# Shared stage: first chunk in halves, masks a round ahead, a negated product on VectorE, early register load

**Profiler page.** One profiled execution on the slowest core, in us unless ns is written; L12 is line 12 of the kernel. 1 busy time (PEld: TensorE's weight loads), 2 busy tenths in 40 slices (PEclk: granted clock), 3 DMA queues, 4 the chain that ended last, 5 costly groups with the idle time before them and its releaser, 6 DMA issues.

```text
span 296.9 us, 6098 instructions
## 1 busy us (share of the span) xinstructions
PE 256.9 (87%) x1566; PEld 203.8 (69%) x1566; DVE 201.9 (68%) x833; ACT 157.0 (53%) x441; POOL 149.1 (50%) x226
## 2 busy tenths in 40 slices
PE   7898999876692969899979959959899999999992
PEld 2456777762331525579969847837899999999992
DVE  3999997761999886799896725845455555555550
ACT  2688889424873625467653612302356565565641
POOL 6937774474000001141877672550047777677777
PEclk9999999999598697999997986997999999999999
DMA  7999732121100000000221220142514535444330
GB/s 199 315 342 398 263 72 55 35 60 41 55 0 0 1 2 0 0 2 3 72 72 38 71 78 32 45 122 78 142 15 66 65 58 70 59 65 57 42 35 4
DMA packets 35688, 23.23 MB, mean 78 GB/s; under 512 B 8400, under 2 KB 32976, under 8 KB 35536
## 3 DMA queue, kind: packets, MB, share of 16 engines
q1 hardware_dynamic: 28020, 18.25, 21.5%
q0 software_dynamic: 6496, 4.24, 10.4%
q10 hardware_dynamic: 1140, 0.36, 0.6%
HBM read 14.60 MB, written 8.57 MB: 78 GB/s over the span
## 4 chain that ended last, share of the span: by engine, by line
PE 45%; DVE 26%; issue 13%; POOL 11%; another core or an unknown queue 1%; DMA 1%; ACT 1%; SPq 1%; POOLq 0%; DVEq 0%; ACTq 0%
POOL out L1514 8%; PE bank L1129 6%; PE bank L1030 5%; PE bank L1032 5%; PE bank L1031 5%; PE bank L1459 5%; DVE bn L170 4%; PE bank L985 3%; DVE R L835 2%; PE bank L1467 2%; PE bank L1048 2%; DVE xn L191 2%; DVE junk L882 2%; DVE nl L832 1%; PE bank L491 1%
## 5 line engine op out<-in xcount | busy, mean ns | idle before, releaser
L1514 POOL DMA_INDIRECT out<-loan,xs x38 | 58.6, 1541 | 38.6 <-DVE loan L1507 20.6
L183 POOL TENSOR_TENSOR rstds<-ve,half 128x4 f32<-128x4 f32 x24 | 25.0, 1043 | 41.3 <-DVE ve L181 31.2
L1120 POOL DMA_INDIRECT routed<-pay,pos_i x32 | 32.2, 1006 | 19.9 <-ACT loan L1152 8.0
L1459 PE MATMUL bank<-w_sb,h_ffn 128*128 (+1 forms) x228 | 31.8, 276 | 1.4 <-ACT h_ffn L1489 1.4
L1498 DVE TENSOR_TENSOR loan<-bank,loan 128x352 f32<-128x352 f32 x38 | 19.9, 525 | 17.4 <-ACT loan L1478 17.4
L1459 PEld LDWEIGHTS bank<-w_sb,h_ffn 128*128 128x128 f32 (+1 forms) x228 | 28.4, 191 | 2.6 <-issue 1.9
L1152 ACT ACTIVATE loan<-bank 128x512 f32<-128x512 f32 (+1 forms) x24 | 14.0, 593 | 29.6 <-PE bank L1032 11.7
L1030 PE MATMUL bank<-w_hi,xs_hi 128*128 x76 | 27.8, 365 | 0.8 <-DVE xr L1258 0.8
L1228 ACT CAST xs_hi<-bank 128x128 fp32r<-128x128 f32 x38 | 10.1, 266 | 31.9 <-PE bank L1459 28.7
L1232 DVE TENSOR_TENSOR xs_lo<-bank,xs_hi 128x128 fp32r<-128x128 f32 x38 | 11.0, 291 | 21.9 <-ACT xs_hi L1228 19.6
L1031 PE MATMUL bank<-w_lo,xs_hi 128*128 x76 | 24.6, 324 | 0.0
(11 more groups left out here) (273 smaller groups left out, 694.3 us busy)
## 6 DMA issues: line engine op xcount, KB each, us to landing
xs<-routed SPq DMA_DIRECT2D x38, 65.0 KB
w_sb<-in_w SPq DMA_DIRECT2D x7, 352.0 KB, 7.5
xr<-in_x SPq DMA_DIRECT2D x8, 256.0 KB, 5.4
cn<-in_ctx SPq DMA_DIRECT2D x8, 256.0 KB, 6.0
cT<-in_ctxT SPq DMA_DIRECT2D x8, 256.0 KB, 6.0
out<-xr SPq DMA_DIRECT2D x8, 256.0 KB
w_sb<-in_w SPq DMA_DIRECT2D x8, 192.0 KB, 9.9
dist<-d SPq DMA_DIRECT2D x7, 128.0 KB, 2.0
```

The costliest lines, as they stand in the source:

```text
L183: return pool_done(pool.tensor_tensor(rstds[:, k, s], ve[:, k, s], half[:, s], ALU.pow))
L1120: pool.indirect_dma_start(routed, bass.IndirectOffsetOnAxis(ap=pos_i[:, n:n + 1], axis=0), pay[:, n, :], None, bounds_check=TABLE - 1).the ...
L1459: m = pe.matmul(Y[i][:, 0:D], h[0:KW[q], i, q, 0:P], w2_flat[0:KW[q], bass.ds(base + q * D, D)], start=(q == 0), stop=(q == KC - 1), skip_ ...
L1514: pool.indirect_dma_start(out_rows, bass.IndirectOffsetOnAxis(ap=xs[:, s % XB, ROW - 1:ROW].bitcast(U32), axis=0), y[:, s % 4, :], None, b ...
```

**Starting point.**

- median of 3 executions: 302.2 us (301.49 to 304.23)
- profiled execution: its own time / its span: 298.16 us / 296.9 us
- busy over the span: TensorE, VectorE, ScalarE, GpSimd: 87%, 68%, 53%, 50%
- 130 to 150 us: TensorE and VectorE busy, granted clock: 19.55 and 17.87 of 20 us, 1.00
- 150 to 160 us: the same: 8.01 and 7.63 of 10 us, 0.83
- 170 to 180 us: the same: 6.39 and 2.33 of 10 us, 0.83
- 190 to 200 us: the same: 6.80 and 6.03 of 10 us, 1.00

**Reference program.**

```python
x = x + attn(layernorm(x))                  # gated scan over 64 steps, 64 sequences, 128 features
x = x + align(ctx, layernorm(x))            # dynamic time warping: path -> sum of ctx rows per position
x = x + ffn(layernorm(x))                   # 7 routed experts (top 1) and a shared one

# ffn, per row
probs = sigmoid(clip(h @ router.T + bias, -50, 50))
p, e = top_1(probs)
total = 0.5 + p
y = 0.5 / total * swiglu_shared(h) + p / total * swiglu[e](h)      # swiglu: silu(h@w1.T) * (h@w3.T) @ w2.T
```

**Patch.**

- The path sums of both halves of the partitions are produced so that one VectorE instruction each, instead of two, forms `middle` and `reach` (the array `minus` goes).
- Chunk 0: the align products go to two banks, are added in two halves; each tile is turned when it is normalised, into two banks, and copied in two halves.
- Masks of chunk 4 and later are made one round earlier than before.
- The shift (mean times deviation, negated) is one VectorE instruction instead of two on GpSimd.
- The split of a chunk's rows into a high and a low part, and the addition of the shared expert's result, stand at other places of the round.
- TensorE's registers for the first tiles are loaded in `finish_shared`. One store of a chunk moves behind the first row loads.

```diff
@@ end of stage 2
-            pe_done(pe.matmul(WT[:, 0:Q], lines[0], both[:, :], start=True, stop=False))
-            m_sum = pe_done(pe.matmul(WT[:, 0:Q], lines[1], both[:, :], start=False, stop=True))
-            pe_done(pe.matmul(SW[:, 0:Q], lines[0], apart[:, :], start=True, stop=False))
-            m_paths = pe_done(pe.matmul(SW[:, 0:Q], lines[1], both[:, :], start=False, stop=True))
+            def paired(o, firsts):
+
+                for h2 in range(2):
+                    r = slice(h2 * T, (h2 + 1) * T)
+                    pe_done(pe.matmul(o[r, 0:NT], lines[0][:, r], firsts[:, h2::2], start=True, stop=False))
+                    m = pe_done(pe.matmul(o[r, 0:NT], lines[1][:, r], both[:, h2::2], start=False, stop=True))
+                return m
+
+            m_sum = paired(WT, both)
+            m_paths = paired(SW, apart)
...
-            m = mark("rstd", c, ln_stats(2, c, m))
-            if c < OWN:
-                return
-            after(pool, m)
-            m = pool_done(pool.tensor_tensor(shift[:, s], mvs[:, 2, s, 0], rstds[:, 2, s], ALU.mult))
-            after(pool, m, m_minus)
-            mark("shift", c, pool_done(pool.tensor_tensor(shift[:, s], shift[:, s], minus[:, s], ALU.mult)))
+            mark("rstd", c, ln_stats(2, c, m))
+
+        def shift_of(c):
+
+            s = slice(c * CT, (c + 1) * CT)
+            dve.wait_ge(*old("rstd", c))
+            mark("shift", c, dve_done(dve.scalar_tensor_tensor(shift[:, s], mvs[:, 2, s, 0], -1.0, rstds[:, 2, s], ALU.mult, ALU.mult)))
@@ split_x becomes two functions
-        def split_x(c):
+        def high_rows(c):
 
             b, a = c % 2, slice(c * CW, (c + 1) * CW)
             after(act, old("xT", c), old("up", c - 2))
-            m = mark("xT_hi", c, act_done(act.copy(xT_hi[:, b, :], xT[:, a])))
-            after(dve, m)
+            mark("xT_hi", c, act_done(act.copy(xT_hi[:, b, :], xT[:, a])))
+
+        def low_rows(c):
+
+            b, a = c % 2, slice(c * CW, (c + 1) * CW)
+            dve.wait_ge(*old("xT_hi", c))
             mark("xT_lo", c, dve_done(dve.tensor_tensor(xT_lo[:, b, :], xT[:, a], xT_hi[:, b, :].bitcast(F32), ALU.subtract)))
@@ shared()
                 if c:
                     m_h = multiply(c - 1, KC - 1, *last)
+                if c == 1:
+                    low_rows(1)
                 yield
                 last = up(c, 0)
-                if c == 2:
-                    finish_x3(0, m_y)
+                if c >= 2:
+                    finish_x3(c - 2, m_y)
                 yield
...
                     m_y = down_all(c - 1, m_h)
-                if 2 <= c < NC - 1:
-                    split_x(c + 1)
+                if 1 <= c < NC - 1:
+                    high_rows(c + 1)
                 yield
                 m_mid = multiply(c, 1, *last)
+                if 1 <= c < NC - 1:
+                    low_rows(c + 1)
                 yield
                 last = up(c, 2)
-                if c >= 2:
+                if c == 0:
+                    high_rows(1)
+                if c == NC - 1:
                     finish_x3(c - 1, m_y)
-                if c < 2:
-                    split_x(c + 1)
                 yield
@@ finish_shared()
-            after(pe, old("assigned", 0)[1])
+            after(pe, *old("assigned", 0)[1:])
+            pe.load(up_reg, up_at[0:1, 0:4])
             turn_x(0)
@@ chunk 0
+        HALF = (ALIGN, X_T, Y), (slice(0, CT // 2), slice(CT // 2, CT))
+
+        def first_align():
+
+            for t in range(CT):
+                pe.wait_ge(*old(("mask", t), 0))
+                o = HALF[0][t // 2]
+                m = pe_done(pe.matmul(o[:, t * D:(t + 1) * D], mk[:, 0, t, :], cn[:, t, :], start=True, stop=True))
+                if t % 2 == 1:
+                    mark(("al", t // 2), 0, m)
+            mark("al", 0, m)
+
+        def first_add():
+
+            for k, s in enumerate(HALF[1]):
+                dve.wait_ge(*old(("al", k), 0))
+                o = HALF[0][k].rearrange("p (t d) -> p t d", d=D)
+                m = dve_done(dve.tensor_tensor(xr[:, s, :], o[:, s, :], xr[:, s, :], ALU.add))
+            mark("x2", 0, m)
+            mark("rstd", 0, ln_stats(2, 0, m))
+
+        def first_turned():
+
+            pe.wait_ge(*old("x2", 0))
+            for t in range(CT):
+                pe.wait_ge(*old(("norm", t), 0))
+                m = pe_done(pe.transpose(HALF[0][1 + t // 2][:, t * P:(t + 1) * P], pay[:, t, 0:D], ident[:, :]))
+                if t % 2 == 1:
+                    mark(("turned", t // 2), 0, m)
+
+        def keep_first_turned():
+
+            for k in range(2):
+                a = slice(k * 2 * P, (k + 1) * 2 * P)
+                act.wait_ge(*old(("turned", k), 0))
+                m = act_done(act.copy(xT[:, a], HALF[0][1 + k][:, a]))
+            mark("xT", 0, m)
+
...
-        align(0)
-        add_aligned(0)
+        first_align()
+        first_add()
...
-        turned(0)
-        keep_turned(0)
+        first_turned()
+        keep_first_turned()
@@ the rounds
         third()
+        mask(4)
+        shift_of(2)
         align(3)
...
-            if turn + 1 < NC:
-                mask(turn + 1)
...
             if fresh:
                 step(r)
+            if turn + 2 < NC:
+                mask(turn + 2)
             due()
+            if turn < NC:
+                shift_of(turn)
             third()
@@ sp_tiles()
-            for c in range(4, NC - 2):
-                store_x3(c)
+            store_x3(4)
...
-                if s in (4, 8):
-                    store_x3(NC - 3 + s // 4)
+                if s in (2, 5, 8):
+                    store_x3(NC - 3 + s // 3)
@@ pe_tiles()
-            pe.load(up_reg, up_at[0:1, 0:4])
```

More of the change, by code:

```diff
@@ L88, in program @@
         half = sb("half", [P, NT])
-        minus = sb("minus", [P, NT])
         scratch = sb("scratch", [1, 1])
@@ L117, in program @@
         m_half = pool_done(pool.memset(half[:, :], -0.5))
-        m_minus = pool_done(pool.memset(minus[:, :], -1.0))
         rb = sb("rb", [P, NE])
@@ L901, in program @@
             lines = [Wd[:, k, :, :].rearrange("q a i -> q (a i)") for k in range(2)]
-            pe_done(pe.matmul(WT[:, 0:Q], lines[0], both[:, :], start=True, stop=False))
-            m_sum = pe_done(pe.matmul(WT[:, 0:Q], lines[1], both[:, :], start=False, stop=True))
-            pe_done(pe.matmul(SW[:, 0:Q], lines[0], apart[:, :], start=True, stop=False))
-            m_paths = pe_done(pe.matmul(SW[:, 0:Q], lines[1], both[:, :], start=False, stop=True))
+            def paired(o, firsts):
[6 more added lines that the diff above has]
+            m_paths = paired(SW, apart)
             keep_busy(8)
-            sums, gaps = (a[:, 0:Q].rearrange("p (n h) -> p n h", h=2) for a in (WT, SW))
             after(dve, m_sum)
-            for h2 in range(2):
-                r = slice(h2 * T, (h2 + 1) * T)
-                m_mid = dve_done(dve.tensor_scalar(middle[r, :], sums[r, :, h2], mirror[r, 4:5], mirror[r, 5:6], ALU.mult, ALU.add))
+            m_mid = dve_done(dve.tensor_scalar(middle[:, :], WT[:, 0:NT], mirror[:, 4:5], mirror[:, 5:6], ALU.mult, ALU.add))
             stage2_end = [m_paths] + [(t.sem, t.n) for t in (dve_done, act_done, pool_done)]
             after(dve, m_paths)
-            for h2 in range(2):
-                r = slice(h2 * T, (h2 + 1) * T)
-                m_reach = dve_done(dve.tensor_scalar(reach[r, :], gaps[r, :, h2], mirror[r, 6:7], 0.125, ALU.mult, ALU.add))
+            m_reach = dve_done(dve.tensor_scalar(reach[:, :], SW[:, 0:NT], mirror[:, 6:7], 0.125, ALU.mult, ALU.add))
         class Region:
@@ L1005, in normed @@
                 for t in range(CT):
-                    m = normalise(2, c * CT + t, pay[:, c * CT + t, 0:D])
+                    m = mark(("norm", t), c, normalise(2, c * CT + t, pay[:, c * CT + t, 0:D]))
                 mark("norm", c, m)
@@ L1220, in program @@
         X = [bank[7][:, CW - P:], bank[1][:, CW - P:]]
+        up_reg = [pe.alloc_register(f"up_expert{k}") for k in range(4)]
         def turn_x(s):
@@ L1425, in pe_tiles @@
         def pe_tiles():
-            up_reg = [pe.alloc_register(f"up_expert{k}") for k in range(4)]
             down_reg = [pe.alloc_register(f"down_expert{k}") for k in range(4)]
-            pe.load(up_reg, up_at[0:1, 0:4])
             for s in range(NS + 2):
```

**Estimate beforehand.** The prediction took TensorE to bound the shared stage, so only its stops counted. Gains of 0.7 (first chunk), 2.0 (masks), 1.0 (clock) and 0.4 us (registers) sum to 4.1 us, giving 298.1 us, 8 in 10 within 294.5 to 302.0.

**After the run.** Over 19 executions of each kernel the median went from 301.68 us (296.88 to 304.23) to 294.04 us (290.27 to 295.88). The two shown profiles differ by less, 298.16 against 296.05 us: the kernel before happened to be profiled in one of its quicker executions, the changed one in one slower than all its others (290.27 to 295.88 us).

What follows compares the result with a forecast made beforehand.

Steps and rivals of the forecast that it cites:

- the first chunk: Chunk 0 ahead of the shared expert's first products: addition and copy half under other work, turning tile by tile; 0.7 us.
- the registers: Between the last turning and the first tile: TensorE's register load goes under the last products; 0.4 us gained.
- the two for the masks: Align near 153 us: masks a round ahead end TensorE's idling, 2.0 us, and the slower products after it, 1.0 us.
- Two stops of about 3.6 us are untouched.: At 173 and 196 us, where all but GpSimd stand still: the change was said to leave both stops as they are.
- 1.0 us for the clock: Products after the mask stop, at granted clock 0.83 from 150 to 160 us: about 1.9 us lost, half counted as gain.
- the way to a slower kernel: Added VectorE work ahead delays products freeing TensorE's banks; a 2 us stop at each of two chunks: 305 us; slower 0.10.
- off the path: Shift on VectorE: adds about 0.17 us a chunk there, frees ScalarE's normalising by some 0.5 us, not counted as gain.
- The tile stage: Routed tiles after the shared stage: keeps its 2.08 us per tile and moves forward whole.

**Why the prediction was right in its sum and wrong in its cause.**

The forecast was 298.1 us from 302.2, 4.1 us less, with a range of 294.5 to 302.0. Measured were 7.6 us between the medians, and a ratio of 0.983, which is 5.1 us of 302. The direction held, and by the ratio (297.1 us) the range; the changed kernel's median itself, 294.04 us, lies 0.5 us below it. The cause did not hold. Of the four terms the first chunk and the registers brought about 0.4 and 0.6 us, the two for the masks, 3.0 us, nothing in this kernel. A gain of 7.26 us and losses of 3.1 and 1.8 us were not in the sum at all. That it came out near is luck.

**The main cause.** In the kernel before, TensorE's results come late to ScalarE and VectorE while GpSimd issues its row scatters back to back, and chunk 7 is turned in the midst of them: the copy started 4.36 us after the turning had ended, and the stretch between the shared expert's fourth and fifth group of down products took 15.51 us. In the changed kernel the copy follows by 0.04 us and the stretch takes 8.25 us. Two parts of the change bring this about together. With the shift (a product that ScalarE's normalising needs) alone put back on GpSimd, two small instructions a chunk, the kernel took 299.86 us instead of 295.09, with the copy late by 4.81 us. With the old order of the shared stage alone put back it took 296.95 us, the copy late by 2.53 us; the times of this one overlap with the changed kernel's (295.63 to 299.01 against 294.07 to 296.23 us), so for the order it is the trace that shows it. That the scatters hold the results up was shown by issuing 24 of them in one row: the copy then came 25.6 us after a turning that was over, and the changed kernel took 318.95 us.

**"Two stops of about 3.6 us are untouched."** This is the step that failed most. The prediction saw them, at 173 and 196 us, where all engines but GpSimd stood, and took them for fixed. The one at 173 us was the largest thing that the change moved. It isn't gone for good: in one profile of the changed kernel TensorE idles 2.68 and 1.05 us between 184 and 188 us, behind routing products that VectorE reads 3.36 us after their end, and in the other 0.86 and 1.06 us. The stop at 196 us went from 3.71 to 1.13 and 2.86 us. GpSimd's going on alone, one scatter each 1.28 us, was the hint in the trace.

**Masks: 2.0 us, and 1.0 us for the clock.** The prediction took away TensorE's wait of 1.99 us for masks at 153 us, by making them a round ahead, and the low clock behind it. The wait was real: masks ahead, alone, in the kernel before, brought 300.60 us from 303.12, a ratio of 0.990, and cut all mask waits after 111 us from 3.0 to 0.7 us. But in the changed kernel the term is worth nothing: with the masks put back it took 293.52 us against 295.09, with overlapping ranges. TensorE stands near 130 us there and reaches the align products late enough, at 155.99 us, for masks made at 155.18. The prediction added a term that another part of the same change had already made idle.

**The stop at 130 us was not foreseen.** The prediction named VectorE work made ahead as the way to a slower kernel, and priced it at two stops of 2 us behind products that free banks. There was one, and elsewhere: the low part of chunk 1, now behind the masks of chunk 4 and the statistics of chunk 3, comes at 131.97 us instead of 128.87, and TensorE waits 2.98 us. The granted clock from 130 to 150 us fell from 1.00 to 0.83, and products went from 0.39 to 0.63 us; before the fall TensorE had stood still. Products are back at 0.39 us from 138.84 us on, after TensorE had worked without a stop since 132.79. The Trainium skill, "TensorE: Matmul & The Clock Gate", section "What's actually happening", says that the clock gate follows how busy the engine was of late; the trace agrees, with the fall behind the stop and the return behind the busy stretch. From the first products to the fourth down group the changed kernel took 50.61 us, 3.1 us more than before. With the low part of chunk 1 alone made early the stop was gone and that stretch took 47.08 us (one profile, at 290.98 us), but ten executions had a median of 298.73 us. What takes the gain back in the others has no trace.

**First chunk: 0.7 us.** About half of it in these profiles, all of it in others. Counted from the align products of chunk 1 at 117.4 to 117.7 us, the shared expert's first products start after 3.04 us instead of 3.42, 0.38 us sooner; by the clock of the whole span it is 0.1 to 0.3 us (120.74 and 120.54 against 120.84). Of TensorE's wait for the copy, 0.77 us, 0.61 us are left. In executions in which the first align products came sooner, the whole way from stage 2's path sums to the shared expert's first products is 9.17 us with the old first chunk (the kernel before with the new order alone) and 8.27 us with the new one (the changed kernel with its masks put back), 0.9 us less.

**Registers of TensorE loaded early: 0.4 us.** About right: TensorE's idle time ahead of the first tile fell from 0.80 to 0.22 us, 0.58 us.

**The shift: "off the path".** ScalarE's earlier start is indeed off the path. What the prediction left out is the other side of the move: GpSimd's queue becomes shorter by 0.20 us twice and two gaps, some 0.5 us a chunk, so that it is done sooner and can pause longer between the scatters. The place of this small product was worth 4.8 us. With it on GpSimd the pause is 0.80 us, in the two profiles of the changed kernel 1.67 and 2.46 us; no run made the pause alone longer.

**The tile stage** went through as forecast, 85.14 and 85.07 us.

**What stays open.** The shown profile of the kernel before is 3.5 to 5 us quicker than its medians, and beside the changed kernel's it shows 2.5 us of gain, of 7.6 and 8.0 us between the medians. The other 5 us have no trace. Two other kernels, one with the new order alone and one with the low part early, spread over 9.5 and 11.8 us; that the spread comes from how the scatters meet TensorE's results fits the largest stop (10.80 us in an execution of 306.04 us) but wasn't tested. By which path a scatter delays TensorE's results isn't known either.

**What to carry to other kernels.**

- When several engines stand with no releaser and one goes on, ask what that one is doing before taking the stop as given; a run that bunches its work shows whether it is the cause.
- Work taken off a queue that looks to be off the critical path can be worth more than its own length: here 0.5 us a chunk on GpSimd decided over 4.8 us.
- Terms read from separate waits of one engine don't add up once another part of the change delays that engine; and what is made "a round ahead" must not stand in front of what is needed in this one.

**What the runs showed of the hardware that was not expected.**

While GpSimd issues indirect row scatters back to back, 1.28 us apart with 0.97 us busy, TensorE's finished products become known to VectorE and ScalarE late, though TensorE's records show them done. With eight in a row behind a pause of 1.2 us or more the turning of chunk 7 wasn't late (0.03 to 0.04 us in three kernels), but 2.53 us in a fourth, where the turning came 4.1 us after their start; and in the changed kernel products that came 8.3 us after the start of such a row were read 3.36 us late. With a pause of 0.8 to 0.9 us it was 4.4 to 4.8 us, with none beyond the usual 0.31 us 5.3 and 10.8 us, and with 24 in a row over 25 us. The Trainium skill, "DMA: Bandwidth & Descriptors", section "SWDGE vs HWDGE vs iDMA", says that for transfers issued from GpSimd, direct or indirect, a core of GpSimd computes the descriptors in software. The 0.97 us that each scatter occupies GpSimd here fit that. By which path a scatter reaches TensorE's results no run here shows.
